# Graph attention with token tiles as the stationary operand, and four layer norms made tile by tile during products

## The diff under test

The layer norm before fc1, the turning of the layer's output, the layer norm before graph attention and the one before the experts are made tile by tile: `normal_row` on VectorE follows each token tile of the product, ScalarE takes one root for each tile, and TensorE turns tile t - 1 behind the product of tile t (`half_rows(..., rows)`). In graph attention h is made with a token tile of 125 stationary and a quarter of W, 192 columns, moving (40 tiles of six matmuls a layer), straight into token rows; the second aggregation has a tile of alpha stationary and 384 columns of h moving, and adds to the stream. The attention vectors have two columns stationary and 384 of W moving, for four column groups of the array; the scores stand in three column groups, with up to 500 tokens moving. Loads of W wait for counts of tiles.

```diff
-        gstage = [kst[:, :], TC[:, TT * N // 2:TT * N // 2 + N]]
+        tail = TT * N // 2
+        h_row = [F1[0:TL, t * D:(t + 1) * D] for t in range(TT - 1)] + [TC[0:TL, tail:tail + D]]
+        wq = [wsl_[:, 0:5 * QW].rearrange("p (k c) -> p k c", k=5) for wsl_ in wsl]
+        wq5 = [TC[:, tail + D + s * QW:tail + D + (s + 1) * QW] for s in range(2)]
...
+        row_stage = [[Y[0:TL, s * D:(s + 1) * D] for s in range(2)], [R[0:TL, free + s * D:free + (s + 1) * D] for s in range(2)],
+                     [ys[s][0:TL, 0:D] for s in range(2)]]
...
-                for name in ("gat_w1", "gat_w2"):
+                sp.wait_ge(S["x_done"], 2)
+                for i in range(8):
+                    layer, q = divmod(i, 4)
+                    s = i % 2
+                    if i >= 2:
+                        sp.wait_ge(S["tile_done"], TILES_H + TT * (i - 1))
+                    at = 0
+                    while at < QW:
+                        m, low_c = divmod(q * QW + at, P)
+                        w = min(P - low_c, QW - at)
+                        block = A[f"gat_w{layer + 1}"][m].rearrange("p (k c) -> p k c", c=P)
+                        sp.dma_start(wq[s][:, :, at:at + w], block[:, 0:5, low_c:low_c + w]).then_inc(S[f"gat_w{s}"], 16)
+                        sp.dma_start(wq5[s][:, at:at + w], block[:, 5, low_c:low_c + w]).then_inc(S[f"gat_w{s}"], 16)
+                        at += w
...
-            def half_rows(kts, f, weights, name, loads):
+            def half_rows(kts, feat, weights, first, rows=None, between=None):
 
                 for t in range(TT):
                     for c in range(2):
                         bank = tile_bank()
                         if t == 0 and c == 0:
-                            pe.wait_ge(S[f"{name}_in"], 16 * loads)
+                            pe.wait_ge(S[first[0]], first[1])
                         for k in range(kts):
-                            mm = nc.tensor.matmul(bank[0:TL, 0:D // 2], f[:, k, tok(t)], weights(k, c * (D // 2)), start=(k == 0),
+                            mm = nc.tensor.matmul(bank[0:TL, 0:D // 2], feat[:, k, tok(t)], weights(k, c * (D // 2)), start=(k == 0),
                                                   stop=(k == kts - 1))
                         mm.then_inc(S["tile_done"], 1)
+                    if rows is not None and t >= 1:
+                        turn_row(rows)
                 pe.wait_ge(S["tile_used"], tiles[0])
+                if between is not None:
+                    between()
+                if rows is not None:
+                    turn_row(rows)
+                    pe.wait_ge(S["side_used"], side[0])
...
-                half_rows(KD, f0, lambda k, at: wo_rows[:, k, at:at + D // 2], "wo", KD)
                 bias_row("fc2_b").then_inc(S["bias_turned"], 1)
-                rows_to_features()
-                pe.wait_ge(S["affine_act"], 3)
-                pe.wait_ge(S["affine_dve"], 3)
+                pe.wait_ge(S["bias_rows"], 4)
+                half_rows(KD, f0, lambda k, at: wo_rows[:, k, at:at + D // 2], ("wo_in", 16 * KD), 1)
                 jobs(3, KD, f0)
-                half_rows(3, f1, lambda k, at: outer[1][:, k, at:at + D // 2], "fc2", KD)
-                rows_to_features()
+                half_rows(3, f1, lambda k, at: outer[1][:, k, at:at + D // 2], ("fc2_in", 16 * KD), 1)
                 jobs(6, KD, f0)
-                half_rows(KD, f1, outer_w, "lra_up", 2 * KD)
+
+                def att_vectors():
+
+                    pe.wait_ge(S["wt_in"], 16)
+                    for k in range(KD):
+                        for j in range(4):
+                            layer, half = divmod(j, 2)
+                            at = (layer * KD + k) * D + half * (D // 2)
+                            mm = nc.tensor.matmul(banks[32 * j:32 * j + 2, 0, 0:D // 2], att_pair(layer, k), wt[:, at:at + D // 2],
+                                                  start=(k == 0), stop=(k == KD - 1))
+                    mm.then_inc(S["vectors_done"], 1)
+
+                half_rows(KD, f1, outer_w, ("lra_up_in", 32 * KD), 1, att_vectors)
             if BLOCKS > 2:
 
-
-                pe.wait_ge(S["wt_in"], 16)
+                pe.wait_ge(S["vectors_out"], 1)
+                for j in range(4):
+                    for b in range(3):
+                        tr = nc.tensor.transpose(banks[:, 1 + j, 2 * b:2 * b + 2], vector_rows[32 * j:32 * j + 2, b * P:(b + 1) * P],
+                                                 ident[32 * j:32 * j + 2, 32 * j:32 * j + 2])
+                tr.then_inc(S["vectors_done"], 1)
+                alpha = Tally(S["alpha_ready"])
                 for layer in range(2):
+                    base = tiles[0]
+                    assert base == TILES_H + 40 * layer
+                    pe.wait_ge(S["att_ready"], layer + 1)
+                    for k in range(KD):
+                        for c, (g, n) in enumerate(SPREAD):
+                            mm = nc.tensor.matmul(banks[32 * c:32 * c + 2, (base + 2) % RING, 0:n * TL],
+                                                  att_v[:, 2 * (layer * KD + k):2 * (layer * KD + k) + 2],
+                                                  f0[:, k, g * TL:(g + n) * TL], start=(k == 0), stop=(k == KD - 1))
+                    mm.then_inc(S["att_done"], 1)
+                    pe.wait_ge(S["att_rows"], layer + 1)
+                    for c, (g, n) in enumerate(SPREAD):
+                        mine = slice(32 * c, 32 * c + 2)
+                        mm = nc.tensor.matmul(banks[:, (base + 3 + c) % RING, 0:n * TL], hs[0][mine, 0:P], hs[1][mine, 0:n * TL],
+                                              start=True, stop=True)
...
-                            mm = nc.tensor.matmul(up[b][:, 2 * m:2 * m + 2], wt[:, (layer * KD + k) * D + m * P:(layer * KD + k) * D + (m + 1) * P],
-                                                  att_pair(layer, k), start=(k == 0), stop=(k == KD - 1))
-                    E.TD[b].inc(mm)
+                    E.TO[0].wait(pe)
+                    E.TO[1].wait(pe)
+                    for c, (g, n) in enumerate(SPREAD):
+                        mine = slice(32 * c, 32 * c + 2)
+                        bank = (up[b], up[1 - b], banks[:, (base + 2) % RING, :])[c]
+                        for t in range(g, g + n):
+                            tr = nc.tensor.transpose(bank[0:TL, 2 * t:2 * t + 2], hs[1][mine, (t - g) * TL:(t - g + 1) * TL],
+                                                     ident[mine, mine])
+                    E.TD[b].inc(tr)
                     E.TO[b].add(1)
-                rows_to_features()
-                staged, alpha = Tally(S["h_staged"]), Tally(S["alpha_ready"])
-                for layer in range(2):
-                    pe.wait_ge(S["att_ready"], layer + 1)
-
-                    job(lambda s, k: att_v[:, 2 * (layer * KD + k):2 * (layer * KD + k) + 2], KD, on(f0), m=2, weights=False)
-                    E.wait_all_out()
-                    job(lambda s, k: hs[0][0:2, 0:P], 1, lambda k, at, n: hs[1][0:2, bass.ds(at, n)], weights=False)
-                    unit([(lambda bank, t=t: bank[0:TL, 2 * t:2 * t + 2], hs[1][0:2, tok(t)]) for t in range(TT)])
-
-                    def job_and_tiles():
-
-                        job(slot_w, KD, on(f0))
+                    for i in range(TT // 2):
+                        for v in range(8 * i, 8 * i + 8):
+                            q, t = divmod(v, TT)
+                            if v == 2:
+                                pe.wait_ge(S["rows_spread"], layer + 1)
+                                E.TO[b].wait(pe)
+                            s = q % 2
+                            if t == 0:
+                                pe.wait_ge(S[f"gat_w{s}"], 64 * (2 * layer + q // 2 + 1))
+                            bank = tile_bank()
+                            for k in range(KD):
+                                mm = nc.tensor.matmul(bank[0:TL, 0:QW], f0[:, k, tok(t)], wq[s][:, k, :] if k < 5 else wq5[s],
+                                                      start=(k == 0), stop=(k == KD - 1))
+                            mm.then_inc(S["tile_done"], 1)
                         for s in range(2):
                             alpha.add(1)
                             alpha.wait(pe)
                             square(s)
-
...
                     E.wait_all_out()
-                    with E.loop(3, jobs=2, units=12 if layer else 6, extra=[(staged, 2)]):
-                        for h in range(2):
-                            staged.add(1)
-                            staged.wait(pe)
-                            back(E.slot(h), gstage)
-                        E.TO[0].wait(pe)
-                        E.TO[1].wait(pe)
-                        done = [agg() for _ in range(2)]
-                        if layer:
-                            for s in done:
-                                E.JO[s].wait(pe)
-                                back(s)
```

(198 more changed lines are left out.)

113 lines of the change are left out of this document (41 added, 72 removed).

## The computation

```python
def _forward(x, ...):                       # transformer layer; x is the layer norm of the stream
    ...
    o = o @ wo.T + bo
    h = x + bits[:, :, 0:1] * o
    xf = _ln(h, ln2_g, ln2_b)
    ff = _gelu(xf @ fc1_w.T + fc1_b) @ fc2_w.T + fc2_b
    out = h + bits[:, :, 1:2] * ff
    down = jnp.einsum('bnd,krd->bknr', out, lra_down)
    up = jnp.einsum('bknr,kdr->bknd', down, lra_up)
    return out + jnp.einsum('bknd,bnk->bnd', up, sel)

def gat_conv(x, src, dst, W, att_src, att_dst, bias, num_nodes):
    h = x @ W
    a_s = h @ att_src
    a_d = h @ att_dst
    e = jax.nn.leaky_relu(a_s[src] + a_d[dst], NEG_SLOPE)
    m = jax.ops.segment_max(e, dst, num_segments=num_nodes)
    e = jnp.exp(e - m[dst])
    denom = jax.ops.segment_sum(e, dst, num_segments=num_nodes)
    alpha = e / denom[dst]
    out = jax.ops.segment_sum(alpha[:, None] * h[src], dst, num_segments=num_nodes)
    return out + bias

x = x + gcn(_layernorm(x))                  # before the change's place
x = x + transformer(_layernorm(x))
h = relu(gat_conv(_layernorm(x), ..., W1, att_src1, att_dst1, b1, n))
x = x + gat_conv(h, ..., W2, att_src2, att_dst2, b2, n)
x = x + experts(_layernorm(x))
```

## Where the time went without the edit

| What | Value |
| --- | --- |
| time, median of 3 runs | 3012.85 us (3010.19 to 3015.22) |
| time of the profiled execution, and its span | 3016.29 us, 3014.6 us |
| TensorE busy | 2671.1 us, 89% of the span |
| VectorE busy | 1079.1 us, 36% |
| ScalarE busy | 526.6 us, 17% |
| attention output product ends, first fc1 job starts | 1412.3 and 1434.0 us |
| fc2 product ends, first lra_down job starts | 1514.0 and 1526.6 us |
| lra_up product ends, softmax of layer 1 starts on VectorE | 1681.0 and 1741.3 us |
| its last alpha is turned, aggregation 1 ends | 1841.3 and 1985.6 us |
| scores of layer 2 start, its softmax may start | 1986.3 and 2004.1 us |
| last pair of aggregation 2 ends, first job of the expert gate starts | 2258.2 and 2278.9 us |

### Its profile

The page is one execution under the profiler, slowest core; times in us unless marked ns, Lnnn a source line. Parts: engine busy times, 40 slices in busy tenths (PEclk is TensorE's granted clock), DMA queues, the critical chain, the costliest instruction groups (busy, mean ns, idle before and its releaser), DMA issues.

```text
span 3014.6 us, 35708 instructions
## 1 busy us (share of the span) xinstructions
PE 2671.1 (89%) x13396; PEld 1653.9 (55%) x13397; DVE 1079.1 (36%) x2213; ACT 526.6 (17%) x900; POOL 383.6 (13%) x290
## 2 busy tenths in 40 slices
PE   5778998999999999998999999999997799999970
PEld 5565745555544444445555655545554577777750
DVE  7788032000276655623232283137113300000006
ACT  0211103111013333321110131013002011111111
POOL 0000000000036666650000000000000000000012
PEclk7998999999999999999999799999998899999995
DMA  2001102200000001030011100000005420133234
GB/s 74 1 1 33 31 11 65 63 32 21 1 1 1 1 1 32 1 78 0 16 52 74 42 16 16 0 5 26 0 22 192 158 115 31 37 125 137 87 123 145
DMA packets 43535, 140.73 MB, mean 47 GB/s; under 512 B 8040, under 2 KB 28003, under 8 KB 40575
## 3 DMA queue, kind: packets, MB, share of 16 engines
q1 hardware_dynamic: 31984, 88.68, 8.2%
q0 software_dynamic: 11456, 50.77, 5.7%
HBM read 115.32 MB, written 25.66 MB: 47 GB/s over the span
## 4 chain that ended last, share of the span: by engine, by line
PE 74%; DVE 12%; issue 7%; DVEq 3%; ACT 2%; POOL 1%; DMA 1%; ACTq 0%; POOLq 0%; SPq 0%
PE job_banks L581 25%; PE job_banks L649 9%; PE job_banks L1078 9%; PE job_banks L1089 8%; PE job_banks L888 4%; PE job_banks L922 4%; PE unit_bank L939 4%; PE job_banks L813 1%; DVE R L1659 1%; DVE hstage L1515 1%; PE job_banks L624 1%; PE job_banks L758 1%; PE job_banks L926 1%; DVE hstage L1811 1%; DVE hstage L1809 1%
## 5 line engine op out<-in xcount | busy, mean ns | idle before, releaser
L581 PE MATMUL job_banks<-F,weights 128*128 128x417 f32 (+1 forms) x1488 | 535.1, 521 | 13.5 <-DVE F L1590 5.0
L581 PEld LDWEIGHTS job_banks<-F,weights 128*128 128x128 f32 x1488 | 284.9, 193 | 254.7 <-issue 254.6
L581 PE MATMUL job_banks<-R,hstage 125*128 125x417 f32 (+1 forms) x720 | 255.0, 515 | 3.9 <-DVE hstage L1789 3.9
L1659 DVE TENSOR_REDUCE R<-job_banks 125x1 f32<-125x417 f32 x360 | 194.0, 586 | 146.3 <-PE job_banks L888 145.7
L758 PE MATMUL job_banks<-hstage 125*128 125x100 bf16 x2160 | 151.6, 231 | 62.2 <-DVE hstage L1515 56.9
L581 PEld LDWEIGHTS job_banks<-R,hstage 125*128 125x128 f32 x720 | 136.3, 190 | 119.9 <-issue 119.9
L888 PE MATMUL job_banks<-R,F 64*125 64x417 f32 x720 | 168.2, 543 | 23.3 <-DVE R L1692 11.0
L758 PEld LDWEIGHTS job_banks<-hstage 125*128 125x128 bf16 x2160 | 122.7, 111 | 87.1 <-DVE hstage L1515 86.7
L1078 PE MATMUL job_banks<-kstage,R 128*128 128x128 f32 x1344 | 157.2, 280 | 8.8 <-issue 7.7
L1078 PEld LDWEIGHTS job_banks<-kstage,R 128*128 128x128 f32 x1344 | 156.4, 197 | 13.7 <-issue 9.5
L922 PE MATMUL job_banks<-F,R 64*125 64x417 f32 x720 | 157.6, 514 | 1.4 <-DVE R L1659 1.4
(11 more groups left out here) (346 smaller groups left out, 3136.5 us busy)
## 6 DMA issues: line engine op xcount, KB each, us to landing
R<-in_down SPq DMA_DIRECT2D x4, 3072.0 KB, 11.2
R<-in_up SPq DMA_DIRECT2D x4, 3072.0 KB, 18.6
F<-in_down SPq DMA_DIRECT2D x4, 3072.0 KB, 10.9
F<-in_up SPq DMA_DIRECT2D x4, 3072.0 KB, 17.7
y_dram<-ystage POOLq DMA_DIRECT2D x24, 384.0 KB, 2.6
weights<-in_wqkv SPq DMA_DIRECT2D x12, 384.0 KB, 2.9
weights<-in_gat_w SPq DMA_DIRECT2D x12, 384.0 KB, 3.0
R<-in_gat_wt POOLq DMA_DIRECT2D x1, 4608.0 KB, 15.8
```

Source lines behind the costliest of these rows:

```text
L581: mm = nc.tensor.matmul(jp[s][0:m, c, 0:n], lhs(s, k), rhs(k, at, n), start=(k == 0), stop=(k == kts - 1))
L1659: V.tensor_reduce(peaks[:, t, h, c:c + 1], banks[0:TL, bank + h, 0:CW], AX.X, ALU.max).then_inc(S["turn_used"], 1)
```

## Expected

TensorE was taken to bound nearly all of the stretch, by its work and handovers. Terms 34 + 8 + 8 + 16 + 29 + 10 = 105 us, 100 taken, gave 2912 us, range 2888 to 2945 us.

## Timing with the edit

Faster: a run takes 3.2% less time than it did.

The changed kernel takes 2915.6 us (median of 4 runs, 2914.16 to 2918.36) against 3013.47 us before; the ratio is 0.9678, with a 95% interval of 0.9666 to 0.9689. That is 98 us less. The profiled execution took 2915.12 us, with a span of 2913.4 us.

The account below looks back on a forecast made before the run.

Parts of the forecast that it names:

- Vectors and scores, layer 1: Stretch from the vectors' start to the softmax, 59.7 us: column groups overlap to about a third, some 25 us remain, 34 us gone.
- Layer 2's opening: Opening of graph attention's layer 2, 18 us before: falls by about 8 us.
- Product h and alpha: Product h beside alpha's turns, both layers: 78 us of passes against 76; only the last job shrinks, 4 us a layer.
- Aggregation 1: Layer 1's aggregation: loses its turns, 16 us gone.
- Aggregation 2 with the norm behind it: Layer 2's aggregation: loses turns and norm behind it, gets 400 passes of 384 columns and inline turns; 29 us gone.
- Norm before fc1 and turn before lra_down: Took 21.7 and 12.6 us; inline turns and the last tile's tail come back, 10 us gained for both.
- Reserve for new handovers: Whole change: 100 us taken from a sum of 105 us, as new handovers cost something.
- exposed weight load at 192 columns: Product h, slower case: each 192-column pass shows its weight load, about 0.19 us; 960 passes cost 180 us more, about 3095 us.
- lack of overlap between column groups: Vectors and scores, higher case: without any overlap of column groups the time is about 2943 us.

## Afterwards

### Why the prediction was right, and which term was off

Forecast were 2912 us, from a sum of 105 us of which 100 were taken; measured were 2915.6 us, 98 us less than before. The main cause is that turns and stages which stood in line with the products on TensorE were taken out of that line. Half of the gain is the two aggregations: with h made straight into token rows, and the second aggregation adding to the stream in token rows, nothing has to be turned around the products. Leaving only these turns (with their staging copies and the addition to the stream that they end in) out of the kernel before, and putting nothing in their place, took it from 3014.1 to 2967.0 us, 47 us. Most of the rest is the stretch before layer 1's softmax, 59.7 us before and 21.6 us after.

That the total lies so near is in part luck: the term for h and alpha came out 6 us too high, the two aggregations and layer 2's opening 5 us too low. The terms follow; the length of a stage is that in the two profiled executions, the time of a whole kernel a median.

- **Vectors and scores, layer 1: forecast 34 us, measured 38.1 us there, less 5.2 us.** The forecast took a column-group overlap to about a third and some 25 us in all; it became 21.6 us. Two loads that the forecast did not name set the 21.6 us: VectorE waits 2.74 us for the counts before it starts the softmax, and TensorE 3.75 us for W. The forecast's price of 31 us for the passes one after the other took all 36 score passes at 500 columns; their chunks are 500, 375 and 375 columns, so that at the forecast's own rate it is 28.2 us, and in one column group at a granted clock of 1.00 the passes took 15.64 and 12.78 us. The inline turns of the norm were not in this term: eight of 0.64 us lengthen the product before it from 78.3 to 83.4 us, so 32.9 us are left. With the vectors made by tiles of W again the kernel took 2930.8 us, 15 us more; with vectors and scores in one column group 2941.3 us, 26 us more. So the swap of the operands and the overlap of the groups both carry the gain: the vectors took 28.39 us with tiles of W stationary, 15.64 us swapped in one group and 4.05 us in four; three groups took 5.24 us for layer 2's scores, one group 12.78 us. The stretch also lost the norm's turns and copies, 11.8 us between vectors and scores in the kernel before; these were not put back alone, so their share rests on the two traces. The Trainium skill, "TensorE: Matmul & The Clock Gate", section "Part 3: Packing small matmuls — row/col tiling", gives 2.38 times for three column groups, with 32 stationary and 512 moving columns. The 2.4 times measured here, with two stationary and 375 to 500 moving columns, agree. "TensorEngine Tiling (Array Packing)" in the Trainium skill, section "Performance Considerations", advises to swap the stationary and the streaming operand where the streaming one is narrow, and to tile columns then. The vectors' 28.39 us, which became 4.05 us, are such a case.
- **Layer 2's opening: forecast 8 us, measured 8.7 us** (18.4 to 9.7 us). With vectors and scores in one column group it took 18.4 us again, so this term is the overlap of the groups, that of the products that spread the score rows over the partitions included.
- **Product h and alpha: forecast 4 us a layer, measured 1.0 and 0.7 us. This is the term that was mis-sized.** The price of a pass was right (0.163 us forecast, 15.60 us for 96 measured, so the weight load of a 192-column pass stays hidden). But the forecast let the job behind the last alpha shrink and overlooked that its passes return in the five steps before, and that TensorE, in the new order, becomes the engine that ends each step: eight tiles and the turns of two alphas take 19.12 us, where VectorE needed 17.1 us for two token tiles (start to start in the trace before). Five such steps are 95.6 us; the old order took five steps of 17.1 us and one more job of 12.6 us, 98.1 us. What is left of that difference goes in the first step, which takes 21.9 us in layer 1 and 22.8 us in layer 2 from the softmax's start.
- **Aggregation 1: forecast 16 us, measured 17.9 us.** The forecast quoted 51.1 us for a pair of jobs, which is layer 2's; layer 1's pair took 46.6 us, of which 42.24 us were passes. The whole aggregation went from 145.0 to 127.1 us, of which the passes are 126.2 us.
- **Aggregation 2 with the norm behind it: forecast 29 us, measured 31.1 us.** With this norm alone put back behind the product the kernel took 2926.0 us, 10.4 us more, so about a third of the term is the norm; the rest, by subtraction, is the turns. The product itself became dearer, 400 passes of 384 columns in place of 360 of 417: 129.25 us for the 400 where the norm stood behind them, against 126.21 us for the 360.
- **Norm before fc1 and turn before lra_down: forecast 10 us, measured 9 us** (4.7 and 4.3 us). These two rest on the two traces; neither was put back alone.
- **Reserve for new handovers: 5 us were taken off the sum.** About as much came back behind the change: from the gate to the end the profiled execution is 4.4 us longer. 2.1 us of that is the gate's first run of passes, 40.13 us where the same 108 took 38.03 us; its first 9.7 us ran at a granted clock of 0.78, where the first 10.1 us of the run before had 1.00. The other 2.3 us have no single place. The code ahead of the change differs by 4.5 us between the same two executions, the other way, so that the reserve fits is luck as far as these runs show.

The two ways in which the time could have come out higher did not happen: no exposed weight load at 192 columns (3095 us), and no lack of overlap between column groups (2943 us; the run in one group, 2941.3 us, comes near that figure).

One limit moved: the opening of layer 1 now ends with loads. TensorE waits 3.75 us for W and VectorE 2.74 us for the counts, both asked for only when VectorE has made the last row of the norm, 3.3 us behind the product. Asking earlier was not tried.

### What to carry to other kernels

Before tuning a product, list what stands in line with it on the same engine: turns of its operands, turns of its result, a norm that starts when the last tile is done. Choosing the stationary operand so that the result comes out in the layout that the next step reads made such turns needless here, for 2.4% more columns (10 x 6 x 768 in place of 6 x 6 x 1250 a product h); leaving these turns out of the kernel before, with nothing in their place, brought 47 us. And when one engine's work between handovers is shortened or moved, add up the new step of each engine: the stage ends with the longest, and 19.12 us on TensorE against 17.1 us on VectorE ate a term of the forecast.

### What was not expected of the hardware

A TensorE that looks full can run at half clock. In the kernel before, the 144 passes of the attention vectors (128 x 128 weights, two columns moving) keep TensorE busy by the records, 28.38 of 28.50 us, yet the granted clock of the window is 0.55, close to the lower of its two levels (1.2 of 2.4 GHz); with these passes put back into the changed kernel it is 0.54. Almost all of that time is also weight load (PEld, 28.29 us). Windows of the kernel before, ahead of these passes and in them:

```profile
core 0: us, PE busy (x) PEld busy (x) DVE busy (x) ACT busy (x) POOL busy (x), PEclk, DMA share, GB/s
1673.00:1681.50 8.50, 7.91 (x25) 4.32 (x23) 2.74 (x6) 0.00 (x0) 0.00 (x0) 1.00 0.00 0
1681.50:1710.00 28.50, 28.38 (x144) 28.29 (x144) 2.93 (x20) 0.21 (x1) 0.53 (x1) 0.55 0.51 110
```

The same vectors by 48 passes of 384 columns ran at 1.00. Windows of the changed kernel, vectors, layer 1's scores, and layer 2's scores:

```profile
core 0: us, PE busy (x) PEld busy (x) DVE busy (x) ACT busy (x) POOL busy (x), PEclk, DMA share, GB/s
...
1673.50:1677.60 4.10, 4.09 (x50) 1.21 (x50) 2.32 (x8) 0.95 (x3) 0.53 (x1) 1.00 0.03 8
1682.00:1689.00 7.00, 6.89 (x36) 1.70 (x36) 0.02 (x1) 0.00 (x0) 0.00 (x0) 0.76 0.98 205
...
1921.20:1926.50 5.30, 5.19 (x36) 1.41 (x36) 0.00 (x0) 0.00 (x0) 0.00 (x0) 1.00 0.00 0
```

Layer 1's scores follow small turns and waits and run at 0.76, 6.89 us; layer 2's follow the aggregation's long run of passes and run at 1.00, 5.19 us of busy time.
